# A graph kernel: smaller chunks in the last pass, indices converted on another engine, and row strips handed over in pairs

### What does this kernel compute?

```python
# spline_conv, used with widths 1->64, 64->64, and 32->32 on shifted coordinates
z = jnp.einsum('ni,kio->nko', x, W).reshape(N * K, Fout)        # K = 125
gathered = z[col[:, None] * K + idx]
msg = jnp.einsum('es,eso->eo', basis, gathered)
out = jax.ops.segment_sum(msg, row, num_segments=N)
return out / jnp.maximum(deg, 1.0)[:, None] + b

# second layer
mi = jnp.zeros_like(x).at[dst].add(e * x[src])
mo = jnp.zeros_like(x).at[src].add(e * x[dst])
h = jnp.concatenate([mi, mo, x], axis=1)
h = jnp.tanh(h @ W1 + b1)   # and three more layers
```

### Which lines change?

Three parts.

1. c2: the cast of the gather indices from float to integer moves from GpSimd to VectorE, which does it for chunk k+2 when it has taken the rows of chunk k. The slot table gets 32 zeroed tiles at its end, since that index now runs past the last chunk.
2. c3 only (`TURNS = 2`): each round is split in two turns of two strips. TensorE fills two banks and signals; ScalarE copies two banks and signals. The loop over strips is now inside the turn, so 8 matmuls on two strips stand where 16 on four strips stood. c2 keeps one turn of four strips.
3. Last pass: chunks of 8 tiles instead of 16, so the loops hold half the instructions and run 118 times instead of 59. The six one-hot matrices of the next chunk are 1024 wide instead of 2048 and are made two per pair in the first three of four pairs, instead of one per pair in the first six of eight. The semaphore `s_all` goes; VectorE waits for the gather count instead.

```diff
 # conv_by_source
+    TURNS = 2 if shifted else 1
+    STRIPS = 4 // TURNS
...
                 pool.wait_ge(s_basis, k * 2 + 2)
-                pool.sem_inc(s_tick, 1)
-                pool.tensor_copy(idx[:, half, :], g.edges[:, ds(k * CH, CH), 3]).then_inc(s_idx, 1)
                 pool.wait_ge(s_idx, k + 1)
...
+            def take_index(k, half):
+                dve.tensor_copy(idx[:, half, :], g.edges[:, ds(k * CH, CH), 3]).then_inc(s_idx, 1)
...
                     if part:
                         kept.then_inc(s_kept_h, 1)
+                        take_index(k + 2, half)
...
             def keep(k, half, rnd):
-                act.wait_ge(s_outer, k * ROUNDS + (rnd + 1 + 2 * ROUNDS))
-                for r in range(4):
-                    last = act.activation(by_round[:, half, r, rnd * TR:(rnd + 1) * TR],
...
-                last.then_inc(s_kept, 1)
+                for turn in range(TURNS):
+                    act.wait_ge(s_outer, k * (ROUNDS * TURNS) + (rnd * TURNS + turn + 1 + 2 * ROUNDS * TURNS))
+                    for r in range(turn * STRIPS, (turn + 1) * STRIPS):
+                        last = act.activation(by_round[:, half, r, rnd * TR:(rnd + 1) * TR],
...
+                    last.then_inc(s_kept, 1)
...
-                pe.wait_ge(s_kept, k * ROUNDS + (rnd + 1))
-                pe.sem_inc(s_pe_turn, 1)
-                for j in range(TR):
-                    q = rnd * TR + j
-                    for r in range(4):
...
-                last.then_inc(s_outer, 1)
+                for turn in range(TURNS):
+                    pe.wait_ge(s_kept, k * (ROUNDS * TURNS) + (rnd * TURNS + turn + 1))
+                    pe.sem_inc(s_pe_turn, 1)
+                    for j in range(TR):
+                        q = rnd * TR + j
+                        for r in range(turn * STRIPS, (turn + 1) * STRIPS):
...
+                    last.then_inc(s_outer, 1)
 # second_layer
-    LOOP = NCHK_B // 2
+    SH = CH // 2
+    LOOP = NT // SH // 2
...
-        NG_CH, NPAIR = CH // G, CH // 2
-        rows = sb1("rows3", [P, 2, 2, CH * P], F16)
-        hot_d = sb1("hot_d3", [P, 2, NJD, CH * P], BF16)
-        hot_s = sb1("hot_s3", [P, 2, NJS, CH * P], BF16)
+        NG_CH, NPAIR = SH // G, SH // 2
+        HOTS = (NJD + NJS) // (NPAIR - 1)
+        rows = sb1("rows3", [P, 2, 2, SH * P], F16)
+        hot_d = sb1("hot_d3", [P, 2, NJD, SH * P], BF16)
+        hot_s = sb1("hot_s3", [P, 2, NJS, SH * P], BF16)
...
-                            dve.wait_ge(s_all, k + 1)
+                            dve.wait_ge(s_gat, k * NPAIR + 2)
...
-                            if follows and pair < NJD + NJS:
-                                last = node_hot(1 - half, pair)
-                                if pair == NJD + NJS - 1:
+                            if follows and pair < NPAIR - 1:
+                                for m in range(pair * HOTS, (pair + 1) * HOTS):
+                                    last = node_hot(1 - half, m)
+                                if pair == NPAIR - 2:
                                     last.then_inc(s_hot, 1)
```

More of the change, by code:

```diff
@@ L212, in program @@
         with ExitStack() as c:
-            g.edges = sb("slot_edges", [P, NTS, SLOT_W], F32, c)
+            g.edges = sb("slot_edges", [P, NTS + 2 * CH, SLOT_W], F32, c)
             g.dst_hi = sb("dst_hi", [P, NTS], F16, c)
@@ L958, in _ @@
             def _(sp):
-                sp.dma_start(g.edges[:, :, :], g.slots.rearrange("(p t) w -> p t w", p=P)).then_inc(s_edges, 16)
+                sp.dma_start(g.edges[:, 0:NTS, :], g.slots.rearrange("(p t) w -> p t w", p=P)).then_inc(s_edges, 16)
                 sp.wait_ge(s_set, 1)
@@ L969, in _ @@
                 st.add(dve.memset(w1x[:, :], 0.0))
+                st.add(dve.memset(g.edges[:, NTS:, :], 0.0))
                 st.add(dve.memset(basis[:, :, :, K3:KB], 0.0))
@@ L1125, in _ @@
                 st = Steps(dve, s_dve2)
-                st.do(dve.tensor_copy(dst_i[:, :], g.edges[:, :, 3]))
+                st.do(dve.tensor_copy(dst_i[:, :], g.edges[:, 0:NTS, 3]))
                 st.do(dve.tensor_scalar(part_i[:, :], dst_i[:, :], 2 * P - 1, None, ALU.bitwise_and))
@@ L1279, in _ @@
                                         ALU.is_equal))
+            def take_index(k, half):
+                dve.tensor_copy(idx[:, half, :], g.edges[:, ds(k * CH, CH), 3]).then_inc(s_idx, 1)
             set_hats(dve, st, v)
             dve.sem_inc(s_set, 1)
-            dve.sem_inc(s_outer, 2 * ROUNDS)
+            dve.sem_inc(s_outer, 2 * ROUNDS * TURNS)
             dve.sem_inc(s_basis, 4)
@@ L1286, in _ @@
                     dve.sem_inc(s_away[h], 16)
+                    take_index(h, h)
             if shifted:
@@ L1316, in make_basis @@
                                         side[:, :].unsqueeze(1).to_broadcast([P, HALF, 2]), ALU.mult))
-                dve.wait_ge(s_outer, k * ROUNDS + (2 * part + 2 + ROUNDS))
+                dve.wait_ge(s_outer, k * (ROUNDS * TURNS) + (2 * part + 2 + ROUNDS) * TURNS)
                 dve.tensor_tensor(basis[:, part, :, :].rearrange("p t (a b) -> p t a b", b=KS),
@@ L1360, in keep @@
             def keep(k, half, rnd):
-                act.wait_ge(s_outer, k * ROUNDS + (rnd + 1 + 2 * ROUNDS))
-                for r in range(4):
-                    last = act.activation(by_round[:, half, r, rnd * TR:(rnd + 1) * TR],
-                                          pa[0:K3, r, 0:TR * P].rearrange("p (j e s f) -> p e j s f", e=REP, s=2, f=width)[:, 0],
-                                          ACT.Copy)
-                last.then_inc(s_kept, 1)
+                for turn in range(TURNS):
+                    act.wait_ge(s_outer, k * (ROUNDS * TURNS) + (rnd * TURNS + turn + 1 + 2 * ROUNDS * TURNS))
+                    for r in range(turn * STRIPS, (turn + 1) * STRIPS):
+                        last = act.activation(by_round[:, half, r, rnd * TR:(rnd + 1) * TR],
+                                              pa[0:K3, r, 0:TR * P].rearrange("p (j e s f) -> p e j s f", e=REP, s=2,
+                                                                              f=width)[:, 0], ACT.Copy)
+                    last.then_inc(s_kept, 1)
             def keep_out(k):
@@ L1392, in _ @@
             pe.sem_inc(s_added, 1)
-            pe.sem_inc(s_kept, 1)
+            pe.sem_inc(s_kept, TURNS)
             pe.sem_inc(s_used, 1)
@@ L1408, in outer_products @@
                     pe.wait_ge(s_basis, k * 2 + (rnd // 2 + 5))
-                pe.wait_ge(s_kept, k * ROUNDS + (rnd + 1))
-                pe.sem_inc(s_pe_turn, 1)
-                for j in range(TR):
-                    q = rnd * TR + j
-                    for r in range(4):
[L1414 to L1418, removed]
-                last.then_inc(s_outer, 1)
+                for turn in range(TURNS):
[4 more added lines that the diff above has]
+                        for r in range(turn * STRIPS, (turn + 1) * STRIPS):
+                            at = slice(32 * r, 32 * r + 32)
+                            last = pe.matmul(pa[0:K3, r, j * P:(j + 1) * P], basis[at, q // HALF, q % HALF, :],
+                                             apart[at, q // HALF, q % HALF, :, :].unsqueeze(1)
+                                             .to_broadcast([32, REP, 2, width]),
+                                             start=True, stop=True)
+                    last.then_inc(s_outer, 1)
             def weigh(k, half, rnd):
                 if rnd == 0:
-                    pe.wait_ge(s_kept, k * ROUNDS + (ROUNDS + 1))
+                    pe.wait_ge(s_kept, k * (ROUNDS * TURNS) + (ROUNDS * TURNS + TURNS))
                     pe.sem_inc(s_pe_turn, 1)
@@ L1790, in second_layer @@
         sb1 = lambda n, s, d=F32: g.sb(n, s, d, bufs)
-        NG_CH, NPAIR = CH // G, CH // 2
-        rows = sb1("rows3", [P, 2, 2, CH * P], F16)
-        hot_d = sb1("hot_d3", [P, 2, NJD, CH * P], BF16)
-        hot_s = sb1("hot_s3", [P, 2, NJS, CH * P], BF16)
+        NG_CH, NPAIR = SH // G, SH // 2
+        HOTS = (NJD + NJS) // (NPAIR - 1)
+        assert HOTS * (NPAIR - 1) == NJD + NJS
+        rows = sb1("rows3", [P, 2, 2, SH * P], F16)
+        hot_d = sb1("hot_d3", [P, 2, NJD, SH * P], BF16)
+        hot_s = sb1("hot_s3", [P, 2, NJS, SH * P], BF16)
         hot_e = sb1("hot_e3", [P, 2, G, DST_SB + SRC_SB], BF16)
@@ L1810, in second_layer @@
         s_hot, s_gat, s_read = sem("s_hot3"), sem("s_gathered3"), sem("s_gathered3_read")
-        s_hote, s_used, s_all = sem("s_hot_e3"), sem("s_msg3_used"), sem("s_hots3_used")
+        s_hote, s_used = sem("s_hot_e3"), sem("s_msg3_used")
         s_prod, s_rest = sem("s_msg3_times_weight"), sem("s_msg3_rest")
@@ L1822, in _ @@
                             sp.dma_start(rows[:, half, kind, :],
-                                         g.local_rows[kind:kind + 1, ds(k * CH, CH), :].rearrange("o t e -> o (t e)")
-                                         .to_broadcast([P, CH * P])).then_inc(s_row[half], 16)
```

(16 more changed lines are left out.)

### Where does the old version spend its time?

How to read it: one execution, slowest core, us unless ns; L and a number is a source line. 1 busy time by engine, 2 the same in 40 slices (tenths; PEclk the granted TensorE clock), 3 DMA queues, 4 the chain that set the end, 5 groups by cost and what they waited for, 6 DMA issues and landing times. The chain is left out here.

```text
span 13676.6 us, 398816 instructions
## 1 busy us (share of the span) xinstructions
PE 9108.2 (67%) x143297; PEld 8071.4 (59%) x143298; DVE 8255.8 (60%) x19219; ACT 5441.3 (40%) x10970; POOL 7426.6 (54%) x7308
## 2 busy tenths in 40 slices
PE   7666666644466766776666666666666677777787
PEld 7566665633356666666555566555554577777774
DVE  5677777768833334334332788555555677777773
ACT  0000000000046666666554000555555556555653
POOL 0477777720057777777764572666666233333331
PEclk6555555555568888888877788999998666666665
DMA  1122222210022221122597322111110111111110
GB/s 50 41 69 68 68 70 68 68 30 0 0 48 45 45 45 45 45 45 45 40 37 30 69 86 81 22 22 21 21 21 17 57 46 49 46 46 46 49 46 16
DMA packets 481131, 603.02 MB, mean 44 GB/s; under 512 B 276577, under 2 KB 276981, under 8 KB 479903
## 3 DMA queue, kind: packets, MB, share of 16 engines
q1 hardware_dynamic: 275932, 392.48, 9.7%
q0 software_dynamic: 183296, 123.50, 9.5%
q10 hardware_dynamic: 21312, 77.60, 1.7%
HBM read 529.72 MB, written 63.39 MB: 43 GB/s over the span
## 5 line engine op out<-in xcount | busy, mean ns | idle before, releaser
L1363 ACT ACTIVATE c_products<-c_pa 125x512 f32<-125x512 f32 (+1 forms) x4736 | 3347.0, 859 | 3241.6 <-PE c_pa L1415 3215.3
L1248 POOL DMA_INDIRECT c_near<-h_rows,c_idx x2368 | 2589.0, 1093 | 820.8 <-issue 694.2
L1415 PE MATMUL c_pa<-c_near_apart,c_basis 32*125 32x128 f32 x37888 | 1593.8, 311 | 1869.6 <-ACT c_products L1363 1036.6
L1415 PEld LDWEIGHTS c_pa<-c_near_apart,c_basis 32*125 32x125 f32 x37888 | 1372.0, 210 | 2139.7 <-issue 2139.6
L739 POOL DMA_INDIRECT slots<-slot_stage,slot_idx x1568 | 1808.9, 1154 | 497.6 <-issue 477.6
L1427 PE MATMUL c_py<-c_products,c_weights 125*64 125x128 f32 (+1 forms) x28416 | 1896.7, 315 | 0.0
L908 POOL DMA_INDIRECT edges_b<-c_send_rows,c_send_idx x1184 | 1341.4, 1133 | 707.2 <-DMA c_send_idx<-edge_idx 357.6
L1975 PE MATMUL acc_mi_mo<-msg,hot_e 128*128 128x32 bf16 x33984 | 1519.1, 187 | 308.5 <-DVE hot_e L1872 163.7
L1427 PEld LDWEIGHTS c_py<-c_products,c_weights 125*64 125x64 f32 (+1 forms) x28416 | 1563.5, 150 | 127.0 <-issue 30.4
L1975 PEld LDWEIGHTS acc_mi_mo<-msg,hot_e 128*128 128x128 bf16 x33984 | 1353.2, 103 | 464.8 <-issue 362.2
L276 PE MATMUL acc_s<-hot_col,hot_row 128*123 128x78 f16 x3136 | 757.1, 410 | 936.0 <-ACT start_table L696 828.4
(11 more groups left out here) (336 smaller groups left out, 15995.4 us busy)
## 6 DMA issues: line engine op xcount, KB each, us to landing
rows<-local_rows SPq DMA_DIRECT2D x236, 512.0 KB, 4.7
hi_rows_in<-hi_rows SPq DMA_DIRECT2D x392, 256.0 KB
dst_rows_in<-dst_rows ACTq DMA_DIRECT2D x148, 512.0 KB
rows_both<-hi_rows SPq DMA_DIRECT2D x196, 196.0 KB
c_near<-h_rows,c_idx POOLq DMA_INDIRECT x2368
near_h<-c_near_h SPq DMA_DIRECT2D x148, 256.0 KB
c_near<-near_h SPq DMA_DIRECT2D x148, 256.0 KB, 2.7
slots<-slot_stage,slot_idx POOLq DMA_INDIRECT x1568
```

What stands on the lines that cost most here:

```text
L1248: pool.indirect_dma_start(near[:, half, q, :], None, g.h1_rows, bass.IndirectOffsetOnAxis(idx[:, half, q:q + 1], 0), bounds_check=NBLK * P ...
L1363: last = act.activation(by_round[:, half, r, rnd * TR:(rnd + 1) * TR], pa[0:K3, r, 0:TR * P].rearrange("p (j e s f) -> p e j s f", e=REP, ...
L1415: last = pe.matmul(pa[0:K3, r, j * P:(j + 1) * P], basis[at, q // HALF, q % HALF, :], apart[at, q // HALF, q % HALF, :, :].unsqueeze(1) .t ...
```

### How fast was the old version?

| | |
|---|---|
| time, median of 3 runs | 13676.4 us (13676.31 to 13684.35) |
| profiled execution | 13678.72 us, span 13676.6 us |
| busy share of the span | PE 67%, VectorE 60%, GpSimd 54%, ScalarE 40% |
| granted TensorE clock, mean | 0.72 of full speed |
| same, 3900 to 7500 us (c2) / 8700 to 10400 (c3) / 10700 to 13600 (last pass) | 0.83 / 0.92 / 0.68 |
| PE busy in these three stretches | 2443.05 of 3600 / 1118.96 of 1700 / 2290.55 of 2900 us |
| instruction queue (q8), 11000 to 13000 us, in the last pass | 377 packets, 6.18 MB |
| same, 9000 to 10200 us, in c3 | none |
| same, whole span | 561 packets, 9.19 MB |

### What was expected?

It took GpSimd to set c2's pace, instruction fetching to stall PE in the last pass, and PE and ScalarE to alternate in c3. Gains of 160 + 240 + 70 = 470 us gave 13200 us, range 13010 to 13420.

### Faster or slower?

Slower: a run takes 2.0% more time than it did.

The changed kernel takes 13948.8 us (median) against 13674.4 us before: the ratio is 1.0201, 95% interval 1.019 to 1.0212. The profiled execution took 13943.0 us, its span is 13941.1 us. The forecast was 13200 us, a gain.

A forecast was written before the change was run, and what follows sets the result against it.

The forecast's parts named there:

- The step that failed: In c3, two strips run less in parallel: 60 instead of 40 ns per product matmul, some 240 us more in the stretch.
- The overlap: In c3, PE waits 409.7 us and ScalarE 490.8; overlap could remove most, with 70 us taken from the whole stage.
- The cap: In c3, GpSimd's scatters, 1007 of 1200 us without the index wait, cap the rest of the gain at 16%.
- The index cast moved off GpSimd: In c2, the cast and the wait for it go, 1.09 us per chunk; over 148 chunks 160 us.
- The shorter loop body in the last pass: Half the body should stay with the engine: 211 us of refetching, with smaller issue waits and pipeline refilling 240 us.
- The wait forecast to come next: In the last pass, VectorE's hot_e is already the next wait, so the gain is no more than 240 us.
- The rival's time: Shorter body still fetched (+211 us), c3's doubled product time costs 200, c2's 160 gained: near 13930 us; slower given 0.07.

### Why was the prediction wrong?

**The main cause.** The change makes the third convolution's products on two row strips at a time instead of four, and in that order TensorE ran at the lower of its two clock levels for the whole stage. The order alone, with one hand-over per round as before, raised the stage from 2027 to 3095 us, with a granted clock of 0.50 instead of 0.92 and 97 ns of busy time per product matmul instead of 40 ns. With the order and the hand-over of before put back and the rest of the change kept, the kernel took 13233 us against 13632 us before it, 2.9% less, instead of 2.0% more.

**The step that failed.** The forecast did see that two strips run less in parallel than four. It sized a product matmul at 60 ns instead of 40 ns, from the weight multiplications, which take 78 ns on two column tiles in one stage and 44 ns on four in another. It noted that part of that difference was the clock, and then left the clock of this stage where it stood, at 0.92. The measured 97 ns is the size at the lower level. In the forecast's own sum, for 1200 us of the stage, 20 ns more for each of 11259 matmuls are 225 us (it says some 240), less than the 409.7 us for which TensorE waited; with the measured 57 ns more they are an estimated 640 us, and the gain turns into a loss. Two things multiply here:

- Less in parallel, at the same level: a round's 32 matmul instructions take 3.09 us on two strips and 2.08 us on four, both at the lower clock, a factor of 1.5 (the forecast's own 60/40).
- The level: on four strips the round takes 2.08 us at the lower and 1.15 us at the upper clock, a factor of 1.8. The forecast had 1.0 for it.

Together they make 2.7, and 97/40 is only 2.4, because the 40 ns are a mean over both levels: the stage before ran at 0.92, with some rounds of 2.08 us among those of 1.15 us.

From the same rows an estimate of the shares: four strips at the lower clock begin a round every 4.20 us, so 148 chunks of four rounds would take 2486 us. From 2024 to 2486 us is the clock, 462 us; from 2486 to the measured 2703 us is the lost parallelism less what the overlap gives, 217 us.

**The overlap works.** The forecast read that TensorE and ScalarE took turns, TensorE waiting 409.7 and ScalarE 490.8 of 1200 us. That was right, and handing over two banks at a time took TensorE's wait away entirely. With two strips at a time in both runs, the stage took 3095 us with one hand-over per round and 2703 us with two, 392 us less. It was bought with an order that costs 1068 us.

**The cap was not reached.** The forecast limited the gain of this stage by GpSimd's scatters, which filled 1007 of 1200 us. In the changed kernel GpSimd waited 532.5 of 1200 us for its indices instead of 193.8, since those are loaded behind the chunks: the slower TensorE set the pace, and whether the scatters would have capped a faster one was not put to the test.

**What was right.** The index cast moved off GpSimd was to give 160 us and gave 168: GpSimd's gathers set that stage's pace, and each chunk lost one wait and one cast from that chain. That the size fits so well is in part luck. The gathers themselves became shorter, 1067 instead of 1092 ns, or 0.40 us for the 16 of a chunk, for a reason that was not looked into, and the wait for VectorE's buffer grew by about as much, from 0.38 to 0.77 us per chunk.

The shorter loop body in the last pass was to give 240 us and gave 264. Its mechanism was tested: with TensorE's body alone made as long as before, 380 instruction packets and 158.0 us of waits for issue came back in 2000 us, and 243 us of the time. The wait forecast to come next, for VectorE's `hot_e`, did not; the largest left is the one for VectorE's reductions, 184.5 us in 2000. Before the change the loop loaded nine packets of 16.4 KB each turn, 147 KB, 525 packets in the pass. The shorter body left 5 in the pass, some 82 KB: it is loaded once and stays. The Trainium skill, page "Runtime: NRT & Kernel Launch", section "Instruction fetch mechanics", gives TensorE's instruction memory as 128 KiB, filled in blocks of 16 KiB. The packet counts agree with both figures: 147 KB is loaded again at each turn, and half of it is not. The same section of the Trainium skill says that a taken branch to a target outside the current window of two pages forces a fetch. Here the trace differs: half of 147 KB is more than four packets, yet the 2000 us from 11500 us on show no packet, so the measurement decides.

**The rival's time came true for another reason.** The forecast's way to a slower kernel ended near 13930 us, close to the measured 13949. It had the body still fetched, at twice as many turns, and 200 us lost in the third convolution. The first did not happen, and the second was 680 us.

**What stays open** is why the clock stays down. The traces show what TensorE did, not what the clock looks at. On four strips, 66% busy, it rose within the first 37 us of the stage, though short stretches at the lower level returned later. On two strips it did not rise in 2703 us of the changed kernel, nor in 3095 us with one hand-over per round. With two full-array matmuls of 256 columns added ahead of every 16 products it stayed down as well; with eight of 512 columns it was 1.00. The Trainium skill, page "TensorE: Matmul & The Clock Gate", Part 1, says that the clock is set by how busy TensorE has been and that activity releases it. Taken as the busy time of the profile, that does not fit this trace: 1200 of 1200 us busy stand beside 0.50, 66% beside 0.92, and the measurement decides. The theory that the clock stays low because the array is used only in part at a time was not borne out by the smaller filler; it fits the larger one, and no run shows it.

### What carries over to other kernels?

Before small matmuls are regrouped, ask how many run at a time afterwards. A hand-over in smaller portions can cost more than it gives if each portion uses fewer row strips: here it gave 392 us and its order cost 1068 us. A split that keeps all four strips in use was not tried; with a bank for each strip it would need more than the four PSUM banks used here, so count them first. Size any change of TensorE's pattern at both clock levels, and look at the granted clock of the stage first: a busy share that goes to 100% is no success if the clock beside it went from 0.92 to 0.50. A loop in which TensorE stands still for microseconds at each turn, with instruction packets in the same stretch, is worth trying with a shorter body; here that gave 243 us.

### What did the hardware show beyond the forecast?

- TensorE at the lower clock from 8420 to 11100 us, while the profile has it busy 2680 of 2680 us.
- More work in nearly the same time: in the third convolution, with eight times the filler columns, the stage took 3959.7 us against 3904.7 us, with a clock of 1.00 instead of 0.50.
- Mixing full-array and row-strip matmuls had a price: 16 strip matmuls took 2.07 us between fillers and 1.55 us in a row, both at the lower clock. What in the mixing costs it was not looked into.
- The granted clock does not always follow from the code. In the edge sort, whose code is the same in all seven traces, it was 0.50 in five and 1.00 in two (the changed kernel and the one with the heavy filler), and TensorE was busy 242 to 246 of the 400 us from 1500 us on at either level. In the third convolution it followed the order of the matmuls: 0.92 in both traces with four strips at a time, 0.50 in all four with two and no filler or the small one.
- The scatter of the edge sort, whose code is the same, took 1169 ns per instruction in the changed kernel and 1154 ns before, some 24 us in all; this was not followed up.
